# Layer 3 of a recommendation tower moved from TensorE to VectorE, with dense features loaded transposed and the last step split by side

**Trace summary.** The page is one execution under the profiler, slowest core; times in us unless marked ns, Lnnn a source line. Parts: engine busy times, 40 slices in busy tenths (PEclk is TensorE's granted clock), DMA queues, the critical chain, the costliest instruction groups (busy, mean ns, idle before and its releaser), DMA issues.

```text
span 379.7 us, 13389 instructions
## 1 busy us (share of the span) xinstructions
PE 337.3 (89%) x6064; PEld 306.5 (81%) x6064; DVE 212.4 (56%) x229; ACT 164.3 (43%) x258; POOL 262.5 (69%) x280
## 2 busy tenths in 40 slices
PE   0476767999789997999999999999999999999986
PEld 0476756999569995799879997899879997999964
DVE  0889952974129741494438653693449751880110
ACT  2465432564215642255415634455425632464522
POOL 6787777777777777777777777777777777774000
PEclk9998989999969999899999999999999999999999
DMA  7999712431133321333114321333124311111000
GB/s 188 257 254 283 231 53 82 117 104 57 54 88 109 102 57 54 92 104 104 55 49 122 87 90 55 99 96 98 55 72 121 98 55 54 55 49 41 1 2 0
DMA packets 19348, 35.55 MB, mean 94 GB/s; under 512 B 6029, under 2 KB 9237, under 8 KB 19322
## 3 DMA queue, kind: packets, MB, share of 16 engines
q0 software_dynamic: 8704, 17.84, 17.1%
q1 hardware_dynamic: 10618, 17.34, 15.9%
HBM read 35.15 MB, written 0.01 MB: 93 GB/s over the span
## 4 chain that ended last, share of the span: by engine, by line
PE 83%; POOL 7%; issue 6%; DMA 2%; ACT 1%; DVE 0%; DVEq 0%
PE bankT L315 35%; PE gram L341 14%; PE bankH L362 11%; PE bankT L328 8%; PE bankH L371 7%; POOL rows L292 7%; PE bankH L360 4%; PE bankH L379 2%; DMA rows<-in_tbl,idx 2%; PE bankH L351 1%; DMA idx<-in_cold_ids 1%; ACT featT L453 0%; ACT featT L462 0%; DVE arena L588 0%; ACT arena L482 0%
## 5 line engine op out<-in xcount | busy, mean ns | idle before, releaser
L292 POOL DMA_INDIRECT rows<-in_tbl,idx x272 | 261.7, 962 | 84.3 <-issue 82.6
L582 DVE TENSOR_TENSOR onehot<-ids_wide,row_no 125x2048 fp32r<-125x2048 int32 (+1 forms) x72 | 170.2, 2403 | 54.0 <-PE bankT L315 53.2
L315 PE MATMUL bankT<-onehot,table_high 125*128 125x256 f32 x608 | 155.1, 294 | 3.6 <-issue 3.6
L315 PE MATMUL bankT<-onehot,table_low 125*128 125x256 f32 x608 | 150.5, 287 | 0.0
L315 PEld LDWEIGHTS bankT<-onehot,table_high 125*128 125x128 f32 x608 | 119.0, 196 | 4.6 <-issue 4.0
L315 PEld LDWEIGHTS bankT<-onehot,table_low 125*128 125x128 f32 x608 | 119.1, 196 | 0.2
L453 ACT COPY featT<-bankT 128x512 f32<-128x512 f32 (+1 forms) x80 | 87.1, 1163 | 19.5 <-PE bankT L328 17.7
L462 ACT COPY featT<-bankT 128x256 f32<-128x256 f32 (+1 forms) x80 | 43.6, 662 | 81.5 <-PE bankT L315 80.8
L341 PE MATMUL gram<-featT 128*32 128x26 f32 x4096 | 54.2, 196 | 16.2 <-issue 10.2
L341 PEld LDWEIGHTS gram<-featT 128*32 128x32 f32 x4096 | 45.9, 111 | 26.9 <-issue 25.1
L588 DVE STREAM_TRANSPOSE arena<-gram 128x832 f32<-128x832 f32 x16 | 16.8, 1050 | 84.5 <-PE gram L341 80.0
(11 more groups left out here) (20 smaller groups left out, 76.4 us busy)
## 6 DMA issues: line engine op xcount, KB each, us to landing
ids_wide<-in_hot_ids SPq DMA_DIRECT2D x32, 256.0 KB, 3.5
rows<-in_tbl,idx POOLq DMA_INDIRECT x272
arena<-in_tbl SPq DMA_DIRECT2D x7, 448.0 KB
arena<-in_tbl SPq DMA_DIRECT2D x2, 560.0 KB
rows<-in_dense SPq DMA_DIRECT2D x16, 64.0 KB
ids_wide<-in_hot_ids SPq DMA_DIRECT2D x8, 128.0 KB, 3.2
wp<-in_w_pairs SPq DMA_DIRECT2D x1, 768.0 KB, 12.8
w2s<-in_w SPq DMA_DIRECT2D x1, 512.0 KB, 12.8
```

The lines of the kernel that those rows point to most:

```text
L292: nc.gpsimd.indirect_dma_start(rows[side][:, slot, :], None, cold[slot - 1][:, :], bass.IndirectOffsetOnAxis(ap=idx[:, i * SIDES + side, s ...
L315: last = nc.tensor.matmul(o, table[h][x][0:R, c, :], onehot[n % RING][0:R, at:at + SB], start=not begun, stop=c == CH[h] - 1 and x == 1, s ...
L582: nc.vector.tensor_tensor(made, given, row_no_of(h0, chunks).broadcast_to(shape), ALU.is_equal)\
```

**Timings so far.**

| | before |
|---|---|
| time, median of 3 | 383.29 us (380.03 to 383.38) |
| the profiled execution | 381.48 us, span 379.7 us |
| TensorE matmul / weight load busy | 337.3 us (89%) / 306.5 us (81%) |
| VectorE busy | 212.4 us (56%) |
| ScalarE busy | 164.3 us (43%) |
| GpSimd busy (272 gathers of 0.96 us, 0.3 us of issue between them) | 262.5 us (69%) |
| id loads of 256 KB, issue to landing | 3.5 us |
| mean granted TensorE clock | 0.978 |

**Task.**

```python
e = stack([tbl_f[ids[:, f]] for f in range(26)], axis=1)          # 2048 x 26 x 128
combined = concatenate([dense[:, None, :], e], axis=1)            # 27 vectors a sample
pairs = einsum('bnd,bmd->bnm', combined, combined)[:, TRIU_I, TRIU_J]
h = concatenate([dense, pairs, dense], axis=1)                    # 607 columns
h = maximum(h @ W_top1 + b_top1, 0)                               # 512
h = maximum(h @ W_top2 + b_top2, 0)                               # 256
y = h @ W_top3                                                    # 1
```

**Modification.** Layer 2 now gives samples on partitions (the hidden layer is the stationary operand, the weights move), and bias, ReLU and layer 3 become three VectorE instructions between a step's two triangles (`results`); TensorE's `layer3` and ScalarE's `hidden2` and `result` are gone. The dense features lie transposed in memory: one load a step into a single buffer `dense_in` replaces two loads and two TensorE transposes, ScalarE copies it to its two places, and the next dense load waits for `copy_dense`. The groups of gathered slots no longer hold the dense slot. The TensorE loop covers steps 1 to 7. Products of side 0 come ahead of the last two gathered groups of side 1. The layers of the last step run by side, with tiles of their own. The cores of the diff:

```diff
-    GROUPS = [range(q, min(q + Q, NC)) for q in range(0, NC, Q)]
+    GROUPS = [range(q, min(q + Q, len(cold))) for q in range(0, len(cold), Q)]
...
-        rows = [sb(f"rows{s}", [P, NC, D]) for s in range(SIDES)]
+        rows = [sb(f"rows{s}", [P, NC - 1, D]) for s in range(SIDES)]
+        dense_in = sb("dense_in", [P, SB])
...
+        def last_hidden1_at(side, m):
+            if side == 0:
+                return bankH[m % 2][:, m // 2 * P:(m // 2 + 1) * P]
+            g = m % 2 * (S // 2) + m // 2 * (P // S)
+            return gram[:, g:g + P // S, :].rearrange("p g j -> p (g j)")
+        def hidden2_at(side):
+            return bankH[0][:, side * H2:(side + 1) * H2]
...
-            def load_dense(i, side):
-                if i:
-                    k, count = cold_filled(i - 1, side, 0)
-                    sp.wait_ge(bankT_full[k], count)
-                sp.dma_start(rows[side][:, 0, :], dense_t[i * SIDES + side, :, :]).then_inc(dense_loaded[side], 16)
+            def load_dense(i):
+                wait(sp, denseT_ready, i)
+                sp.dma_start(dense_in[:, :], dense[:, i * SB:(i + 1) * SB]).then_inc(dense_loaded, 16)
...
+                sp.wait_ge(y_ready, i + 2)
+                sp.dma_start(out[i, :, :], y_col[:, i, :])\
...
+            load_dense(0)
+            for n in range(2, RAW_PLACES):
+                load_raw(n)
...
-                load_dense(i, 0)
-                load_ids(i, 0)
-                load_ids(i, 1)
-                load_ids(i, 2)
-                load_dense(i, 1)
-                load_ids(i, 3)
-                load_ids(i, 4)
+                load_dense(i)
+                for lot in range(NL):
+                    load_ids(i, lot)
...
-                if q == 0:
-                    pe.wait_ge(dense_loaded[side], i * 16 + 16)
...
-                if side == 1:
-                    wait(pe, y_taken, i)
+                if side == 0:
+                    pe.wait_ge(y_ready, i + 1)
...
+            def layer2(i, side):
                 for c in range(M1):
-                    if m == 0 and c % 2 == 0:
+                    if side == 0 and c % 2 == 0:
                         pe.wait_ge(hid1_ready, i * 2 + (c // 2 + 1))
-                    last = nc.tensor.matmul(hidden2_at(m), w2s[:, c, w], hid1[:, c, :],
+                    last = nc.tensor.matmul(hidden2_at(side), hid1[:, c, side * P:(side + 1) * P], w2s[:, c, :],
                                             start=c == 0, stop=c == M1 - 1)
-                if m == M2 - 1:
-                    last.then_inc(hid2_full, 1)
-            def layer3(i):
-                pe.wait_ge(hid2_ready, i + 1)
-                for c in range(M2):
-                    last = nc.tensor.matmul(bankH[1][0:1, 0:SB], w3s[:, c:c + 1], hid2[:, c, :],
-                                            start=c == 0, stop=c == M2 - 1)
-                last.then_inc(y_full, 1)
+                last.then_inc(hid2_full, 1)
+            def last_pairs(i, side):
+                pe.wait_ge(pairs_ready, i * SIDES + (side + 1))
+                for c in range(C):
+                    last = nc.tensor.transpose(bankT[2 - side][:, c * P:(c + 1) * P],
+                                               pairs[side][:, c * P:(c + 1) * P], ident[:, :])
+                last.then_inc(pairsT_full, 1)
+            def last_layer1(i, side):
+                if side == 0:
+                    pe.wait_ge(denseT_ready, i + 1)
+                    pe.wait_ge(y_ready, i + 1)
+                pe.wait_ge(pairsT_ready, i * SIDES + (side + 1))
+                b = slice(side * P, (side + 1) * P)
+                for m in range(M1):
+                    if m > 1:
+                        pe.wait_ge(last_hid1_ready, side * M1 + (m - 1))
+                    o, w = last_hidden1_at(side, m), slice(m * P, (m + 1) * P)
+                    nc.tensor.matmul(o, wd[:, w], denseT[:, b], start=True, stop=False)
+                    for c in range(C):
+                        last = nc.tensor.matmul(o, wp[:, c, w], pairsT[:, c, b], start=False, stop=c == C - 1)
+                    last.then_inc(last_hid1_full, 1)
+            def last_layer2(side):
+                for c in range(M1):
+                    pe.wait_ge(last_hid1_ready, side * M1 + (c + 1))
+                    last = nc.tensor.matmul(bankT[side][:, 0:H2], hid1[:, c, side * P:(side + 1) * P], w2s[:, c, :],
+                                            start=c == 0, stop=c == M1 - 1)
+                last.then_inc(last_hid2_full, 1)
...
                 hot_lot(i, 4)
                 transpose_group(i, 1, 2)
-                if first:
-                    products(i, 0)
-                    transpose_group(i, 1, 3)
-                    transpose_group(i, 1, 4)
-                    products(i, 1)
-                    return
+                if not first:
+                    layer2(b, 0)
+                products(i, 0)
                 transpose_group(i, 1, 3)
-                layer2(b, 0)
+                if not first:
+                    layer2(b, 1)
                 transpose_group(i, 1, 4)
-                products(i, 0)
-                layer2(b, 1)
                 products(i, 1)
-                layer3(b)
             for side in range(SIDES):
                 pe.wait_ge(slack_ready, side + 1)
             step(0, first=True)
             pe.wait_ge(small_loaded, SMALL * 16)
             pe.wait_ge(wd_ready, 1)
-            step(1)
-            with pe.Fori(2, STEPS) as i:
+            with pe.Fori(1, STEPS) as i:
                 step(i)
             last = STEPS - 1
-            transpose_pairs(last, 0)
-            transpose_pairs(last, 1)
-            for m in range(M1):
-                layer1(last, m)
-            for m in range(M2):
-                layer2(last, m)
-            layer3(last)
+            last_pairs(last, 0)
+            last_layer1(last, 0)
+            last_pairs(last, 1)
+            last_layer2(0)
+            last_layer1(last, 1)
+            last_layer2(1)
...
+            def place_dense(i):
+                act.wait_ge(dense_loaded, i * 16 + 16)
+                for side in range(SIDES):
+                    nc.scalar.copy(by_sample(side)[:, :, 0], dense_in[:, side * P:(side + 1) * P])
             def copy_dense(i):
-                for side in range(SIDES):
-                    k, before = visit(i, "cold", side, 0)
-                    act.wait_ge(bankT_free[k], before + 1)
-                    last = nc.scalar.copy(denseT[:, side * P:(side + 1) * P], by_sample(side)[:, :, 0])
-                last.then_inc(denseT_ready, 1)
+                nc.scalar.copy(denseT[:, :], dense_in[:, :]).then_inc(denseT_ready, 1)
             def copy_pairs(i, side):
                 act.wait_ge(pairsT_full, i * SIDES + (side + 1))
+                bank = bankT[2 - side] if i == STEPS - 1 else bankH[side]
...
-            def hidden2(i):
-                act.wait_ge(hid2_full, i + 1)
-                for m in range(M2):
-                    last = nc.scalar.activation(hid2[:, m, :], hidden2_at(m), ACT.Relu, bias=b2s[:, m:m + 1])
-                last.then_inc(hid2_ready, 1)
-            def result(i):
-                act.wait_ge(y_full, i + 1)
-                wait(act, y_stored[i % 2], i // 2 * 16)
-                nc.scalar.copy(y_row[:, i % 2, :], bankH[1][0:1, 0:SB]).then_inc(y_taken, 1)
+            def last_hidden1(side):
+                for m in range(M1):
+                    act.wait_ge(last_hid1_full, side * M1 + (m + 1))
+                    nc.scalar.activation(hid1[:, m, side * P:(side + 1) * P], last_hidden1_at(side, m), ACT.Relu,
+                                         bias=b1s[:, m:m + 1]).then_inc(last_hid1_ready, 1)
             def step(i):
                 b = i - 1
-                act.wait_ge(denseT_ready, i)
                 copy_cold(i, 0, 0)
+                place_dense(i)
                 copy_hot(i, 0)
                 copy_cold(i, 0, 1)
                 copy_hot(i, 1)
                 copy_hot(i, 3)
                 copy_cold(i, 1, 1)
                 hidden1(b, 1)
+                copy_dense(i)
                 copy_hot(i, 4)
                 copy_cold(i, 1, 2)
                 copy_cold(i, 1, 3)
                 copy_cold(i, 1, 4)
-                copy_dense(i)
-                hidden2(b)
-                result(b)
             for h in (0, 1):
                 high(h)
             copy_cold(0, 0, 0)
+            place_dense(0)
...
+            def results(i):
+                dve.wait_ge(hid2_full, i * SIDES + SIDES)
+                both = bankH[0][:, :].rearrange("p (s h) -> p s h", h=H2)
+                nc.vector.tensor_tensor(both, both, b2s[:, :].unsqueeze(1).broadcast_to([P, SIDES, H2]), ALU.add)\
+                  .then_inc(biased, 1)
+                dve.wait_ge(biased, i + 1)
+                for side in range(SIDES):
+                    last = nc.vector.scalar_tensor_tensor(weighed[:, side, :], hidden2_at(side), 0.0, w3s[:, :],
```

(102 more changed lines are left out.)

**Forecast.** The prediction took TensorE to set the step. Its terms, -13.1 + 11.3 + 1.8 - 2.5, gave -2.5 us, with perhaps 1 back for a lower clock: from 383.3 to near 381; it predicted 380.5 us, range 374 to 388.

**Effect.** Change in run time: +2.9%.

The changed kernel took 392.61 us (median of 4, 391.18 to 394.78) against 381.66 us before (379.56 to 383.38): a ratio of 1.0294, 95% interval 1.0211 to 1.0378, slower by 11 us. The forecast was 380.5 us within 374 to 388.

The account below looks back on a forecast made before the run.

Parts of the forecast that it names:

- The ids wait in step 0: Step 0: next step's ids wait behind the dense load for copy_dense, so triangle and side 1 products start late; 11.3 us lost.
- Steps 1 to 7 give 8.8 us back: TensorE, steps 1 to 7: removing layer 3 (0.81 us) and two dense transposes (about 0.44) saves 1.25 us per step.
- Late ids cost each loop step 0.3 us: Loop steps: the chain to the triangle takes 13.8 us against 13.5 of TensorE work; about 0.3 lost, 1.8 over six steps.
- One first pass of 4.3 us saved: TensorE, steps 1 and 2: each is a first pass through new code; the change removes one, saving 4.3 us.
- The last step 2.5 us shorter: Tail from last products to result copy's end, 18 us: split by side so work overlaps, it shortens by about 2.5 us.
- A lower clock after the idle time: Whole run: the new idle time may lower the clock and give back perhaps 1 us of the gain.
- The strongest way to slower: Loop steps: dense and id loads 1.5 us longer make each wait for the triangle; about 390 us; slower overall 0.23.
- The gathers did not bind: GpSimd: gathers issue without pause until about 347.5 us, some 6 us before TensorE needs the last, so they do not bind.

**Why the prediction was wrong.**

The main cause of the 11 us is the wait that the single dense buffer puts on the in-order load queue. The next step's ids (from which VectorE makes the one-hot pieces) stand behind a dense load that waits for `copy_dense`; in step 0 that copy ends only at 55.7 us, the pieces that VectorE makes ahead of the first triangle start at 60.2 instead of 44.4 us, and the products of side 1 wait 13.8 us for that triangle. The wait alone, added to the kernel before, made it slower by 11.4 us (391.84 against 380.48). With the ids ahead of the dense load and the results stored once, the changed kernel took 375.66 us, 13.7 less than with one store and the wait (389.35), on two chips on which the kernel before differed by 1.4.

The forecast had this loss in its sum, so the loss is not what made it miss; what was to pay for it did not come. Along the two profiled executions, and beside what the forecast's terms add up to for the same stretch: step 1 began 10.9 us late (forecast 11.3); steps 1 and 2 gave 6.0 back (6.2); steps 3 to 6 lost another 4.9, where they were to give 3.8; the last step and the end gave 0.1, where they were to give 3.8.

- *The ids wait in step 0, 11.3 us lost.* Right in mechanism and size: step 1 started 10.9 us late.
- *Steps 1 to 7 give 8.8 us back, 1.25 each, for layer 3 and two transposes taken from TensorE.* This is the step that failed. The loop steps of the changed kernel took 41.9 to 42.3 us, the late ones aside, where a step had taken 41.8 to 42.1. The two transposes were worth 0.2 in place of 0.44 (a chain piece of 6 takes 0.66, of 5 takes 0.55), so with layer 3 (0.81 us) 1.0 a step was taken away. And the new order, which the forecast took as free, costs the rest of what could be won: the products of side 1 now come right behind the transpose of the last gathered group and wait 0.7 us for ScalarE to copy it, in every loop step. With the old order put back, on top of the ids first and one store, a step took 41.2 us. So some 0.6 us a step was there to win, and the order cost about that much; why not the whole 1.0 is open.
- *Late ids cost each loop step 0.3 us.* About right in size, and paid as well: the wait made a loop step 0.2 us longer in the kernel before (42.1 against 41.9 us on average, steps 3 to 6) and in the changed kernel with one store (42.2 against 42.0, steps 2 to 6). The way is not shown: the forecast's 7.05 us for the three pieces stands in no row (they took 6.68), and the trace shows no loop step in which the products wait for the triangle of side 0, only the copy's wait.
- *One first pass of 4.3 us saved.* Right, a little too large: with the loop from step 1 alone the kernel before gained 3.4 us.
- *The last step 2.5 us shorter.* Right for the engines: from the end of the last products to the last result it took 14.2 us instead of 16.5 (the forecast read 18). But the store behind it, issued at 386.13 with the span ending at 389.4, takes 3.3 us, where the store of one row took 1.6 (378.13 to 379.7); with 64 B a partition in place of 8 it took 2.1.
- *Not in the sum at all: the stores.* They became 128 writes of 8 B in each step. In the changed kernel, steps 4 and 5 ran 3.3 and 1.3 us over those before, with the second triangle 3 to 4 us late after its products: that is 4.6 of the 4.9 us lost in steps 3 to 6. A single store at the end, the wait kept, brought 3.3 us by the medians (389.35), not clear of the intervals; no step was late there, and steps 3 to 6 lost 1.2. Where the ids' wait was gone, the stores cost some 13 us by the medians (389.24, from 382.31 to 391.01, against 375.66 with one store and 376.74 with stores of 512 B a partition); even the fastest execution with them is 5 us above the slowest with one store (377.15).
- *A lower clock after the idle time, about 1 us.* The clock did fall: the granted clock was 0.50 (1.2 of 2.4 GHz) from 60 to 75 us, behind a TensorE that had stood idle for most of 14 us; before, it was 0.74 from 54 to 60 us and 1.00 from 60 to 70. No run prices it apart from the wait.
- *The strongest way to slower, about 390 us: loads 1.5 us slower, so that every loop step waits for the triangle.* The time came near that figure by another way; the trace has that wait once, in step 0.

The gathers did not bind, as forecast for this kernel, but they are close: once ids, stores and order were mended, the last gather ended the chain.

That a loop repays here goes against a sentence of the Trainium skill, "Runtime: NRT & Kernel Launch", section "Instruction fetch mechanics", by which kernels prefer full unrolling where possible because a taken branch can cost a fetch. Its account of the fetch in blocks of 16 KiB goes with this case: the busier instruction queue moved 0.29 MB in 18 packets, some 16 KB each, and 0.20 MB in 12 in the changed kernel. With the loop from step 1 alone it was 12 too, and the step that is no longer new code took 42.0 instead of 45.5 us.

What stays open: why the narrow stores cost more where the ids come first, and by which path they hold up TensorE and VectorE, whose gaps the trace puts down to "issue", to the products or to "remote" (another core or an unknown queue). The gaps called "remote" stood ahead of three second triangles of the changed kernel (17.5 us in all) and of two with the ids first (10.0), and in none of the kernels with one store or with wide ones.

**What to carry to other kernels.**

When a load moves in an in-order queue, cost what stands behind it, and in the first iteration by itself: here one wait, paid almost wholly before the loop, was worth more (11.4 us) than all that the change saved. A buffer that replaces two needs its release early, or its load last in the queue. Matmuls taken out pay only if the order around them leaves no new wait for a copy just made: here a wait of 0.7 us a step took what was won. Results went out best in one store at the end (375.66 us) or in writes of 512 B a partition (376.74), not in writes of 8 B in each step (389.24).

**What the runs showed of the hardware.**

A store of 1 KB from 128 partitions, 8 B each, disturbed far more than its size: in the 5 us from 0.5 us before it the gather packets took 42 to 50% of the DMA engines' time in the changed kernel (70.3% in the worst step with the ids first), where beside a store of 512 B a partition they took 19.5 to 22.9%. Not every such step was late; the worst ran 6.7 us longer, with TensorE's products spread over 9.5 us in place of 3.8 and the granted clock at 0.50 behind them. The Trainium skill, "DMA: Bandwidth & Descriptors", section "Specifications", gives 512 B as the least transfer for full rate, below which the engine reads, modifies and writes; the trace agrees in that 512 B was harmless and 8 B was not. That such writes slow the gathers, and that steps with them are late on TensorE and VectorE, is what these runs add; the path is open.
